# Norms of tiles 2 and 3 built chunk by chunk in the first pair, and two orders changed in the mixer

**Profile.** How to read it: one execution, slowest core, us unless ns; L and a number is a source line. 1 busy time by engine, 2 the same in 40 slices (tenths; PEclk the granted TensorE clock), 3 DMA queues, 4 the chain that set the end, 5 groups by cost and what they waited for, 6 DMA issues and landing times.

```text
span 4328.0 us, 64782 instructions; the slowest of 8 cores (4323.2 to 4328.0 us)
## 1 busy us (share of the span) xinstructions
PE 4279.8 (99%) x19736; PEld 1926.6 (45%) x19736; DVE 3172.8 (73%) x4763; ACT 1896.0 (44%) x3096; POOL 338.8 (8%) x714
## 2 busy tenths in 40 slices
PE   8999999999999999999999999999999999999999
PEld 3444444444444444444444444444444444444444
DVE  5568878787888875888878677876766667676755
ACT  6544434444444435666665656442332424242311
POOL 0010101010100101111101001000000000000000
PEclk9999999999999999999999999999999999999999
DMA  9987979797977865233322213657585757667474
GB/s 274 321 275 207 286 216 293 218 300 226 279 247 236 268 224 178 88 108 103 102 82 66 88 59 115 212 185 236 187 259 171 256 189 234 209 206 236 168 231 150
DMA packets 224737, 864.13 MB, mean 200 GB/s; under 512 B 27232, under 2 KB 55952, under 8 KB 219024
## 3 DMA queue, kind: packets, MB, share of 16 engines
q1 hardware_dynamic: 179280, 702.63, 49.4%
q0 software_dynamic: 45120, 157.37, 13.0%
HBM read 721.47 MB, written 159.38 MB: 204 GB/s over the span
## 4 chain that ended last, share of the span: by engine, by line
PE 92%; DVE 3%; DMA 2%; issue 1%; ACT 1%; SPq 1%; DVEq 0%; ACTq 0%; POOLq 0%
PE ps L496 63%; PE ps L532 24%; PE ps L521 4%; DVE h_t L1072 2%; DMA xe_t<-x 1%; SPq L1678 0%; PE ps L482 0%; DVE cp_t L1200 0%; PE ps L478 0%; PE ps L550 0%; DMA ln_t<-wr 0%; DMA x_t<-x 0%; DMA ws_s<-w_t 0%; DVE x_t L1155 0%; DVE ln_t L934 0%
## 5 line engine op out<-in xcount | busy, mean ns | idle before, releaser
L496 PE MATMUL ps<-bt_t,w_t 128*128 128x512 bf16 x6720 | 1464.8, 379 | 10.9 <-ACT cp_t L690 3.8
L496 PE MATMUL ps<-h_t,w_t 128*128 128x512 bf16 x6720 | 1459.5, 379 | 4.0 <-DVE x_t L1130 4.0
L496 PEld LDWEIGHTS ps<-bt_t,w_t 128*128 128x128 bf16 x6720 | 652.5, 98 | 815.0 <-issue 38.5
L496 PEld LDWEIGHTS ps<-h_t,w_t 128*128 128x128 bf16 x6720 | 657.1, 98 | 798.3 <-issue 6.8
L690 ACT ACTIVATE cp_t<-ps 128x512 f32<-128x512 f32 x720 | 429.1, 597 | 1097.5 <-PE ps L496 994.1
L1072 DVE SCALAR_TENSOR_TENSOR h_t<-ps,b_t,cp_t 128x512 bf16<-128x512 f32 x720 | 536.4, 750 | 405.3 <-PE ps L496 357.4
L1130 DVE TENSOR_TENSOR x_t<-x_t,ps 128x512 f32<-128x512 f32 x600 | 410.7, 685 | 257.6 <-PE ps L496 257.0
L532 PE MATMUL ps<-h_t,w_t 128*128 128x512 bf16 x2048 | 445.0, 379 | 0.9 <-ACT h_t L738 0.5
L532 PE MATMUL ps<-bt_t 128*128 128x512 bf16 x1920 | 419.1, 380 | 4.9 <-ACT h_t L723 4.9
L1094 DVE TENSOR_TENSOR h_t<-h_t 128x1024 bf16<-128x1024 bf16 x480 | 309.3, 685 | 23.5 <-ACT h_t L684 10.6
L532 PEld LDWEIGHTS ps<-h_t,w_t 128*128 128x128 bf16 x2048 | 200.3, 98 | 243.0 <-issue 2.0
(11 more groups left out here) (148 smaller groups left out, 3411.5 us busy)
## 6 DMA issues: line engine op xcount, KB each, us to landing
w_t<-ws_s SPq DMA_DIRECT2D x480, 896.0 KB, 6.4
xs_t<-x_s POOLq DMA_DIRECT2D x144, 256.0 KB, 5.8
ws_s<-w_t SPq DMA_DIRECT2D x224, 128.0 KB, 7.7
xe_t<-x_s POOLq DMA_DIRECT2D x112, 256.0 KB, 6.6
x_s<-x_t SPq DMA_DIRECT2D x56, 512.0 KB, 14.1
xout<-x_t SPq DMA_DIRECT2D x56, 512.0 KB, 7.4
x_t<-x_s SPq DMA_DIRECT2D x56, 512.0 KB, 7.6
x_t<-x SPq DMA_DIRECT2D x48, 512.0 KB, 16.6
```

What stands on the lines that cost most here:

```text
L496: ins = e.matmul(ps[bank[key]][:], wsl[r % NW][:, col:col + P], rhs, start=(k == 0 and prod in (P1, P2, P7)), stop=(k == nk - 1), skip_gro ...
```

**Old kernel.**

| what | value |
|---|---|
| time, median of 3 | 4342.12 us (4336.86 to 4495.15) |
| the profiled execution, its own time | 4329.75 us |
| its span, slowest core (all cores) | 4328.0 us (4323.2 to 4328.0) |
| TensorE busy | 4279.8 us, 99% of the span |
| VectorE busy | 3172.8 us, 73% |
| ScalarE busy | 1896.0 us, 44% |
| DMA, mean over the span | 200 GB/s |

**Computes.**

```python
def _layernorm(x, axis=-1, eps=1e-5):
    m = mean(x); v = var(x)
    return (x - m) / sqrt(v + eps)

def _hawk_forward(x, ...):                       # the mixer, DIM = 1024
    gate, xa = split(einsum('btc,ec->bte', x, w_in))
    xc = causal_conv4(xa, w_conv) + b_conv
    forget, inp = split(einsum('bte,fe->btf', xc, w_gates) + b_gates)
    alpha = exp(-8.0 * softplus(forget_base) * sigmoid(forget))
    beta = sqrt(1.0 - alpha ** 2 + 1e-06)
    u = beta * sigmoid(inp) * xc
    h = scan(h = alpha * h + u)                  # along the 2048 positions
    y = gelu(gate) * h
    return einsum('bte,ce->btc', y, w_out)

def ffn(x): return relu(x @ w1 + b1) @ w2 + b2   # 1024 -> 4096 -> 1024

x = x + 0.5 * ffn(_layernorm(x))                 # x: (32, 2048, 1024) float32
x = x + _hawk_forward(_layernorm(x))
x = x + 0.5 * ffn(_layernorm(x))
```

**Modification.** It does five things. Norms 2 and 3 get their sums of chunks on VectorE (`sums`), with the casts and squares on ScalarE (`cast_square`), chunk by chunk beside the weight preparation of the first pair, into buffers of their own (`early`, `running`); the centred tile is scaled into its place later. Tile 2 is loaded as soon as tile 1's statistics are done, and tile 3 takes tile 2's buffers over. Their statistics stand early in the second half. In the mixer the roots of tile 0 come after tile 1's gelus. In its last tile six of the output additions come in pairs ahead of three recurrences.

```diff
 # pe_order
-                        if hf == 0 and i == 1:
-                            yield ("stat", 1)
+                        if i == 1:
+                            yield ("stat", 1 + hf)
 ...
-                        if hf == 1 and i in (11, 12):
-                            yield ("stat", i - 9)
+                        if hf == 1 and i == 0:
+                            yield ("stat", 3)
 # buffers of the granules of tiles 2 and 3
+        if n == 2:
+            return tx_f[:, c, :], f"xt{c}", None
+        if n == 3:
+            return tx_f[:, c % 4, :], f"xt{c % 4}", (2, c) if c < 4 else (3, c - 4)
+    early = {2: xe, 3: half(bt_t[:, 10240:12288], TS)}
+    def running(n):
+        if n in early:
+            return cp[:, 3, :], cp[:, 4, :], [cp[:, 5, :]] * 2
+        return sx_t, sq_t, x2_t
 # TensorE, stat
-                if n >= 4:
+                if n >= 2:
                     w.wait_ge("sum", n, what)
-                if n < 4:
+                if n < 2:
                     dst, col = xn_of(n)
 # ScalarE, cast_square
+            if n in early:
+                dst = early[n][:, c, :]
+                if n == 3 and c == 0:
+                    w.wait_ge("lnd", 2, "x", KC - 1)
+                    w.wait_ge("lna", 2, "sq", KC - 1)
 ...
+                if n in early and c >= 2:
+                    w.wait_ge("lnd", n, "q", c - 1)
+                elif c == 1 and n == 3:
+                    w.wait_ge("lnd", 2, "q", KC - 1)
 # ScalarE, hawk
-            if t == 1:
-                for c in range(KC):
-                    root_of(0, c)
 ...
             for c in range(KC if t < NT - 1 else KC // 2):
                 gelu_of(t, c)
+            if t == 1:
+                for c in range(KC):
+                    root_of(0, c)
 # ScalarE, first pair
                     if i % 4 == 3:
                         prepare(16 + i // 4 + 3)
+                    if i in (7, 11, 15, 19):
+                        cast_square(3, 4 + (i - 7) // 4)
+                    if i == 2:
+                        stat_a(2)
+                    elif i == 6:
+                        stat_b(2)
 ...
+                elif i in (19, 23, 27, 31):
+                    cast_square(2, (i - 19) // 4)
             for u in range(16 * hf + 11, min(16 * hf + 19, NPREP)):
                 prepare(u)
-        for n in (2, 3):
-            for c in range(KC):
-                square_all(n, c)
-            stat_a(n)
-            stat_b(n)
+                if hf == 0:
+                    cast_square(*((2, u - 7) if u < 15 else (3, u - 15)))
+                elif u == 27:
+                    stat_a(3)
+                elif u == 28:
+                    stat_b(3)
 # VectorE, last tile of the mixer
-            for c in range(2, KC):
-                add_out(t - 1, c)
+            for c in range(2, 5):
+                add_out(t - 1, 2 * c - 2)
+                add_out(t - 1, 2 * c - 1)
+                recurrence(t, c)
+            for c in range(5, KC):
                 recurrence(t, c)
 # VectorE, first pair
+        norm2, norm3 = sums(2), sums(3)
+        def norm_steps(u):
+            if u == 21:
+                yield from variance(2)
+            if 9 <= u < 16:
+                yield next(norm2)
+                yield next(norm2)
+            elif u in (17, 18, 19, 21, 22, 23, 24):
+                yield next(norm3)
+                yield next(norm3)
+            if u == 25:
+                yield from centre(2)
         def second_pair():
-            yield from casts(2)
-            yield from casts(3)
-            yield from variance(2)
-            yield from normalise(2)
-            yield from variance(3)
-            yield from normalise(3)
+            yield from scale(2)
+            yield from scale(3)
             yield from operand_sums(0, 1)
 ...
                     blocks(u)
                     weight_sums(u)
-                if hf == 1 and i >= 10:
-                    for _ in range(8 if i < 12 else 6):
-                        next(bg, None)
+                    for _ in norm_steps(u):
+                        pass
+                if hf == 1 and i == 3:
+                    for _ in variance(3):
+                        pass
+                elif hf == 1 and i == 4:
+                    for _ in centre(3):
+                        pass
+                elif hf == 1 and i == 9:
+                    more = second_pair()
+                elif hf == 1 and i > 9:
+                    for _ in range(3):
+                        next(more, None)
 # GpSimd, load_granule
-            elif n == 4:
-                w.wait_ge("stat", 3, "q")
+            elif n == 2:
+                w.wait_ge("stat", 1, "q")
+            elif n == 4 and c < 4:
+                w.wait_ge("acast", NPREP - 1)
+                w.wait_ge("sums", NPREP - 1, 4)
             else:
-                w.wait_ge("unit", "fd", 0, 3, 1, 1)
+                w.wait_ge("xn", 2, 3)
```

More of the change, by code:

```diff
@@ L298, in build_nc @@
     tx_f = bt_t[:, 8192:12288].rearrange("p (a b) -> p a b", b=TS)
-    sqb_t = [lnq_t, half(bt_t[:, 8192:10240], TS), lnq_t,
-             half(xs_t[:, :, :].rearrange("p a b -> p (a b)"), TS)]
+    sqb_t = [lnq_t, half(bt_t[:, 8192:10240], TS)]
+    early = {2: xe, 3: half(bt_t[:, 10240:12288], TS)}
     a21_t = [cp_t[:, i * GRAN // 2:(i + 1) * GRAN // 2].bitcast(BF16) for i in range(NW)]
@@ L397, in granule_at @@
         if n == 4:
-            prior = (3, c - 1) if c >= 4 else None
+            prior = None
         elif n == 34:
@@ L592, in cast_square @@
             xx = granule(n, c)
[L593 to L597, removed]
+            if n in early:
[3 more added lines that the diff above has]
+                    w.wait_ge("lna", 2, "sq", KC - 1)
+            else:
+                dst, col = xn_of(n)
+                dst = dst[:, c, col:col + TS]
+                if c == 0:
+                    for ev in xn_free(n):
+                        w.wait_ge(*ev)
+            _, sq, x2 = running(n)
+            e.activation(dst, xx, AF.Copy).then_inc(S.sig("act", "cast", n, c), 1)
             S.also("lna", n, "cast", c)
             if c == 0:
-                w.wait_ge("stat" if n == 4 else "sum", earlier(n), "q")
-                o = sq_t
-            else:
-                o = x2_t[c % 2]
-                if c >= 3:
+                if n == 4:
+                    w.wait_ge("acast", NPREP - 1)
+                    w.wait_ge("sums", NPREP - 1, 4)
+                elif n > 2:
+                    w.wait_ge("sum", earlier(n), "q")
+                o = sq
+            else:
+                o = x2[c % 2]
+                if n in early and c >= 2:
+                    w.wait_ge("lnd", n, "q", c - 1)
+                elif c == 1 and n == 3:
+                    w.wait_ge("lnd", 2, "q", KC - 1)
+                elif c >= 3:
                     w.wait_ge("lnd", n, "q", c - 2)
@@ L611, in square_all @@
             xx = granule(n, c)
-            if c == 0 and n >= 2:
-                w.wait_ge("acast", NPREP - 1)
-                w.wait_ge("sums", NPREP - 1, 4)
             e.activation(sqb_t[n][:, c, :], xx, AF.Square).then_inc(S.sig("act", "sqb", n, c), 1)
@@ L883, in xn_free @@
         if n < 4:
-            return [] if n < 2 else [("acast", NPREP - 1), ("sums", NPREP - 1, 4)]
+            return [] if n < 2 else [("acast", NPREP - 2), ("sums", NPREP - 2, 4)]
         if n in (4, 5):
@@ L911, in sums @@
         def sums(n):
+            sx, sq, x2 = running(n)
             for c in range(1, KC):
@@ L915, in sums @@
                     a = granule(n, 0)
-                    w.wait_ge("stat" if n == 4 else "sum", earlier(n), "x")
+                    if n == 4:
+                        w.wait_ge("acast", NPREP - 1)
+                        w.wait_ge("sums", NPREP - 1, 4)
+                    elif n > 2:
+                        w.wait_ge("sum", earlier(n), "x")
                 else:
-                    a = sx_t
+                    a = sx
                     w.wait_ge("lnd", n, "x", c - 1)
@@ L923, in sums @@
                     w.wait_ge("stat", earlier(n), "q")
-                o = sb_t[:, 0, :] if c == KC - 1 else sx_t
+                o = sb_t[:, 0, :] if c == KC - 1 else sx
                 e.tensor_tensor(o, a, b, ALU.add).then_inc(S.sig("vec", "sx", n, c), 1)
@@ L932, in sums @@
                     w.wait_ge("lnd", n, "q", c - 1)
-                o = sb_t[:, 1, :] if c == KC - 1 else sq_t
-                e.tensor_tensor(o, sq_t, x2_t[c % 2], ALU.add).then_inc(S.sig("vec", "sq", n, c), 1)
+                o = sb_t[:, 1, :] if c == KC - 1 else sq
+                e.tensor_tensor(o, sq, x2[c % 2], ALU.add).then_inc(S.sig("vec", "sq", n, c), 1)
                 S.also("lnd", n, "q", c)
@@ L955, in variance, with centre @@
             yield
-        def normalise(n):
+        def centre(n):
             dst, col = xn_of(n)
+            if n in early:
+                dst, col = early[n], 0
             w.wait_ge("lna", n, "meanb")
```

(53 more changed lines are left out.)

**Forecast.** The prediction took TensorE to bound the kernel almost everywhere. Its terms, 5 + 6 + 4 + 1 - 4 = 12 us, gave 4342 - 12 = 4330 us, with a range of 4318 to 4344 us.

**After the run.** About level: a run takes 0.38% less time than it did.

| | before | after |
|---|---|---|
| time, median | 4344.2 us (lowest 4336.76) | 4324.53 us (lowest 4320.1) |
| ratio of the times | | 0.9962, 95% interval 0.9952 to 0.9972 |
| the profiled execution's own time | 4329.75 us | 4320.1 us |
| its span, slowest core (all cores) | 4328.0 us (4323.2 to 4328.0) | 4318.6 us (4310.2 to 4318.6) |

The kernel is faster by 0.38%, (1 - 0.9962) x 4344 = 16.5 us, with an interval of 12 to 21 us; that is within 2%. The two profiled spans differ by only 9.4 us. Both numbers are right: the profiled execution of the kernel before, at 4329.75 us, was quicker than each of the four that the ratio counts, 4336.76 to 4344.2 us.

The account below looks back on a forecast made before the run.

Parts of the forecast that it names:

- term 4 us: Mixer: gelus before tile 0's roots remove TensorE's 4.9 us wait for the first gelu; later gates may take back about 1 us.
- 1 us of the 1.6 us wait: Mixer: output additions in pairs may save 1 of the 1.6 us that TensorE waits for them.
- 5 + 6 - 4: First pair: 5 us of idleness filled, 6 us from fewer statistic matmuls, against 4 us lost to tile 2's early load.
- The 28 statistic matmuls: First pair: VectorE's sums let two tiles give back 28 matmuls, 6.0 us, all on TensorE's path.
- the 5 us that were said: 250 to 275 us: most of TensorE's 5.3 us of idleness should go, as work moves under the first pair's matmuls.
- I expect 4 us of it on the path: First pair: tile 2's early load, 7 us of traffic on full transfer engines, costs TensorE 4 us.
- the way to end slower at 4350 us: Both halves: whole 7 us plus second stall, ScalarE's squares awaiting VectorE's sums and late weights; slower by over 2%: chance 0.02.

**Why the prediction was right, and which steps missed.**

The prediction was 4330 us within 4318 to 4344, 12 us less than 4342 and within 2%; measured were 4324.53 us and a fall of 16.5 us (12 to 21). Direction, range and size class held. Two of the five terms were mis-sized, and one had the wrong cause.

The main cause of the gain is the mixer. With only its two edits the kernel was 10.9 us faster (ratio 0.9975, interval 0.9962 to 0.9988), and TensorE's stretch through the mixer went from 1118.6 to 1108.4 us. With only the roots moved behind the gelus the ratio was 0.998 (0.9968 to 0.9992) and the stretch 1111.4 us. So the roots (square roots of tile 0, which ScalarE now takes after tile 1's gelus) are 7.2 us of the mixer's 10.2, and the output additions in pairs the other 3.

**The roots, "term 4 us": mis-sized, 7.2 us in place of 4.** The prediction took the wait of 4.9 us for the first gelu and gave 1 us back for later gates. No gate took anything back. The gelu had stood behind eight roots and a table load, 6.3 us together, and starts 6.4 us earlier now. And the wait had a second price that it left out: TensorE's granted clock was 0.66 on average from 1730 to 1740 us, and the 16 matmuls behind the wait took 5.74 us instead of 3.45 us. After the change that stretch had 48 matmuls in place of 24, at clock 1.00. The Trainium skill, "TensorE: Matmul & The Clock Gate", section "What's actually happening", says that the array's clock passes either four or eight of eight pulses, by how busy it has been. A mean of 0.66 and slow matmuls behind an idle TensorE agree with it. The lesson of the step: 4.9 us of idleness cost 7.2 us.

**The additions, 1 us of the 1.6 us wait: mis-sized, 3 us.** Between the kernel with the roots alone and the one with both edits two waits vanish, the 1.6 us named and 1.0 us of the last output products, which the prediction did not count. The size rests on the traces; by the ratios the two kernels are 2.2 us apart, within the noise.

**The first pair, "5 + 6 - 4" = 7 us: sum fair, one step false.** With the first pair's part alone the kernel was 4.8 us faster (ratio 0.9989, interval 0.9974 to 1.0004; by the mean over the cores 6.3 us). That is the least certain of the parts, since its interval reaches 1. The 28 statistic matmuls are gone as said, 6.0 us, and so are the waits at the end of the pair, 4.3 us on average over the cores; on the slowest core TensorE is busy for 24.92 of the 25 us from 250 us on, where it was for 19.71, so the 5 us that were said came.

**"I expect 4 us of it on the path", for the early load of tile 2: the step that failed.** The transfer engines had room where it went, DMA share 0.60 from 25 to 50 us before and 0.93 after. TensorE's waits for evictions (results that ScalarE moves out of its accumulation banks) from 60 to 130 us, behind that load, grew from 2.2 to 3.3 us only. No run left the early load out alone, so even this 1.1 us is read from the traces. The larger cost came from elsewhere, and that both together came near the 4 us is luck: 3.5 us of new waits near 170 us. VectorE's variance of norm 2 was placed behind units 20 and 21 of the weights; VectorE waited for their loads, ScalarE sat 10.05 us before its logarithm, and the evictions behind it came late. With the variance moved two units forward, those waits were zero. The prediction had most of this mechanism, an engine in order that waits for VectorE and late weights and holds back evictions, but as the way to end slower at 4350 us and with ScalarE's squares; it happened at the logarithm, and cost 3.5 us.

The measured pieces, 7.2 + 3.0 + 6.0 + 4.3 - 1.1 - 3.5, come to 15.9 us beside 16.5 us. The forecast was 4.5 us short mainly because both terms of the mixer were too small, 5 us in place of 10.2.

**What was first read from the two traces was wrong.** They show a lead of 7.5 us at the statistics of norm 4 (in the second pair) shrink to 0.5 us at the mixer, and TensorE's waits in pairs 2 to 7 grow from 5.4 to 11.1 us, as if the gain were paid back. But the kernel with only the mixer's edits, whose first pass is that of before, had 12.4 us of such waits. On that chip the first-pair part alone was 5.8 us ahead at norm 4 and 6.3 us ahead at the end, by the mean span over the cores; the whole change with the variance moved was 11.7 us ahead at norm 4 and 10.9 us at the mixer. The profiled execution of the kernel before was a quick one: at 4329.75 us it was the quickest of the 29 executions counted here, and 10 us under the mean of the four that it was timed with, where that of the changed kernel was 3 us under the mean of its six. These 7 us lie between the 9.4 us of the spans and the 16.5 us of the times. The same unchanged kernel took 4330.8 to 4333.2 us on one chip and 4341.5 to 4348.9 us on another. Why the two differ by 12 us stays open; the profiles put a part of it into TensorE's waits in pairs 2 to 7, 8.5 us on the quicker chip against 12 us on the other.

**What to carry to other kernels.**

Price a wait of TensorE with the matmuls behind it: look at the granted clock and the mean duration after the gap, and add what they lost. Where an engine works in order, put a short operation that another engine's queue stands behind ahead of work that waits for loads. And before a shift between two traces is called paid back, profile a kernel that has only the other part of the change, on the same chip: here that trace overturned the reading. When a lead is read from the cores of one execution, look at their spread too.

**What the runs showed of the hardware.**

- An idle stretch of 4.87 us of TensorE was followed by 16 matmuls of 5.74 us in sum, against 3.45 us at the full clock.
- In the first pass the transfer engines cost TensorE time. With 12 of the 20 transfers that rewrite the mixer's weights (1 MB read and 0.5 MB written, each) taken out of pairs 2 to 4, TensorE's waits there fell from 8.4 to 1.7 us, and put into pairs 6 and 7 they made 23 us of waits. The Trainium skill, "DMA: Bandwidth & Descriptors", section "Issuing engines are not separate DMA queues", says that transfers started by SyncE, ScalarE or GpSimd run on the same 16 DMA engines and interleave. The runs agree: with GpSimd's weight transfers gone from 500 to 1100 us, the weight loads that SyncE starts landed after 7.1 us in place of 12.3 us (medians), and the DMA share per 200 us was 0.74 to 0.76 in place of 0.84 to 0.86.
- Two chips, each at one time, ran the same kernel 12 us apart, 0.3%, without overlap over 9 and 15 executions. Differences of this size between kernels were compared here on one chip.
- On ScalarE a table load of 1.28 us stood at each change between roots and gelus in the mixer.
